# A fifth channel tile whose numerator ScalarE and GpSimd make, in the WKV phase of a gated transformer layer

## The chip, the cores and the metric

The kernel runs on one NeuronCore of a Trainium2 chip. The metric is the device time of one execution in microseconds (us). The engines are TensorE (PE in the profile; PEld is its weight load), VectorE (DVE), ScalarE (ACT), GpSimd (POOL) and the queue of SyncE (SP), which issues the DMAs here. They run side by side and meet at semaphores: an engine that reaches a wait stands still until the count is there, and everything queued behind it on that engine stands with it.

## The reference, cut to what matters

`x` is 8 batches x 512 positions x 1024 channels. Two parts follow each other:

```
x = x + tanh(g_xattn) * WKV(k = layernorm(x), v = ctx)
x = x + tanh(g_ffn)   * FFN(layernorm(x))      # dynamic int8 quantisation, 1024 -> 4096 -> 1024, gelu
```

WKV is a scan over the 512 positions, for each channel by itself, with decay w and first-position bonus u. The kernel computes it without the running maximum, with k shifted by a constant:

```
aa[t+1] = d * aa[t] + exp(k[t]) * v[t]         # numerator state
bb[t+1] = d * bb[t] + exp(k[t])                # denominator state
y[t]    = (aa[t] + e^u * exp(k[t]) * v[t]) / (bb[t] + e^u * exp(k[t]))
```

The FFN needs the largest absolute value of its whole input for the quantisation scale, so it can't begin before the last batch of the WKV phase is done.

## The kernel before, in words

The first phase (about 20 to 305 us) does WKV for the 8 batches. A batch is 8 steps, one for each tile of 128 channels; batches 1 and 2 stand in the body of a loop of three turns, so odd and even batches have their own instructions; batch 0 and batch 7 are written out. All engines walk through the same (batch, step) pairs, and each has a list of work in a fixed order. What a step s of batch b does:

- PE transposes exp(k)v and exp(k) of the tile into two PSUM banks, numerator in bank 2(s%2), denominator in bank 2(s%2)+1 (`kv_transpose`, L1584). It runs one step ahead, and a tile may be transposed only when the join of tile s-2, which used the same banks, is done. Tile 0 of the next batch also needs the products exp(k)v of that batch.
- DVE copies the first position (L1084 or L1088), runs two scans of 511 positions (L1072, in `scan_one`), one for the numerator, one for the denominator, and then joins the state with e^u times the term from PSUM (L1093, a scalar_tensor_tensor). For a tile in `BY_POOL` it joins the denominator only (512 elements wide); for the others it joins both (1024 wide).
- For a tile in `BY_POOL` the numerator's join is made in two parts: ACT writes e^u times the PSUM bank into one of two term buffers (`scale_num`, L841; "scale(s)" below), and POOL adds this to the scanned state (`add_state`, L616; "add(s)"). Since ACT and DVE may not read one PSUM bank at once, DVE's copy and scans of such a tile wait for scale(s) (`num_act`), and then run denominator first.
- ACT makes 1/denominator by Ln and Exp (`reciprocal`, L824 and L827; "log(s)" and "exp(s)"); POOL multiplies ("divide(s)", L635); PE adds the product to x in PSUM (L1607, L1611); ACT brings this back (`y_tiles`, L794).

Beside that the engines work on the neighbours: ACT makes sums, squares and exp(k) of batch b+1 and squares of the new x of batch b-1 (L765, L773, L789, L816), POOL the products exp(k)v (`ekv`, L628) and the coefficients of the layernorm (L600 to L607), DVE the statistics of two tiles of x in steps 0 and 1 (L1126) and the maxima of the squares of batch b-1: one in step 4, one in step 6, two in step 7 (L1162).

Orders that matter below. ACT, at the start of its step s, does scale(s+1) if that tile is in `BY_POOL`, and then log(s), work of its own for the neighbours, exp(s); scale(0) of the next batch stands at the start of step 7. POOL, at its step s, does add(s) first, then in steps 0, 1, 5 and 6 two products exp(k)v, in step 3 the coefficients of the layernorm, and then divide(s).

The two term buffers are shared out in turn: entry i of `BY_POOL` has buffer i % 2 (`term_at`). `term_free(b, s)` is the count of adds that scale(s) waits for, so that the buffer is free again. With four entries, tiles 0 and 5 have buffer 0, and tiles 2 and 7 buffer 1. So scale(0) of a batch waits for add(5) of the one before. In the last batch tile 7 is done in halves by another function, and not by ACT and POOL.

Of the kernel before, what the change touches and what calls it, by code (L numbers as in the profile page):

```python
# [59 lines left out]
def flamingo_wkv_ffn(nc, x, ctx, g_xattn, g_ffn, time_decay, time_first, w1, b1, w2, b2, out):  # L60
# [30 lines left out]
    with ExitStack() as es:  # L91
# [177 lines left out]

        RAMP_GELU = G0 * NTB  # L270
        LAST = NB - 1
        BY_POOL = (0, 2, 5, 7)

        HT = T // 2

        def by_pool(s, last):
            return s in BY_POOL and not (last and s == NC - 1)

        def split_before(n_batch, s):

            return len(BY_POOL) * n_batch + sum(k < s for k in BY_POOL)

        def term_at(s):
            return BY_POOL.index(s) % 2

        def term_free(n_batch, s):

            i, n = BY_POOL.index(s), len(BY_POOL)
            back = 2 if i > 1 else i + 1 + (n - 1 - i) % 2
# [32 lines left out]
        with nc.Block() as block:  # L322
# [249 lines left out]
            def _(pool):  # L572
# [57 lines left out]
                def divide(b, n, s):  # L630
                    pool.wait_ge(recip, n + 1)
                    if s in BY_POOL:
                        pool.wait_ge(num_pool, split_before(b, s) + 1)
# [113 lines left out]
            def _(act):  # L747
# [88 lines left out]
                def scale_num(b, s):  # L836

                    n = NC * b + s
                    act.wait_ge(kv_T, n + 1)
                    ge(act, num_pool, term_free(b, s))  # L840
                    nc.scalar.activation(TERM[:, term_at(s), :], bank(2 * (s % 2)), ACT.Identity, scale=eu[:, s:s + 1]  # L841
                                         ).then_inc(num_act, 1)
# [19 lines left out]
                def batch(b, gen_next, par, first, last):  # L862
                    for s in range(NC):
                        if s < NC - 1:
                            if by_pool(s + 1, last):
                                scale_num(b, s + 1)
                        elif not last and 0 in BY_POOL:
                            scale_num(b + 1, 0)
# [979 lines left out]
```

## Time and profile before

| what | before |
|---|---|
| median of 3 runs | 1175.02 us (1174.62 to 1176.34) |
| the profiled execution, its own time | 1176.87 us |
| its span, first to last instruction | 1175.1 us |
| busy over the span: PE, DVE, ACT, POOL | 1061.1, 904.1, 637.5, 444.5 us |
| L1093, joins | 63.6 us, 63 instructions |
| L841, scales | 21.3 us, 31 instructions |
| L616, adds | 39.5 us, 31 instructions |

How to read it: busy time is a sum over the whole span, and PE leads it since the FFN is nearly all matmuls. The first phase is another matter: there PE is idle for a quarter of the time and DVE, ACT and POOL carry it. In rows of the trace, L1093 is line 1093 of the kernel; "[0.62 <-ACT arena L841]" says that the engine sat idle for 0.62 us before this instruction, and that an instruction of line 841 on ACT ended the wait. On ACT the next instruction often starts some 0.1 us before the one ahead has ended in the record.

### The profile page before, as it was taken

The numbers are of one execution on the slowest core, as the hardware profiler recorded it, in microseconds if no ns is written. First come the engines' busy times: TensorE is split into PE (matmuls) and PEld (weight loads), VectorE is DVE, ScalarE is ACT, GpSimd is POOL, SyncE is SP. The second block draws the span as 40 slices with busy tenths as digits, with TensorE's granted clock in tenths as the row PEclk, the third lists the DMA queues.
The fourth block names the chain that finished last, engine by engine and source line by source line (L and its number), as shares of the span: only waits on it lengthen the run. The fifth ranks groups of instructions, "written<-read, shape, count | busy, mean of one in ns | idle before, by whom it ended". The sixth has DMA issues, their size and how long they took to land.

```text
span 1175.1 us, 18423 instructions
## 1 busy us (share of the span) xinstructions
PE 1061.1 (90%) x5431; PEld 579.0 (49%) x5431; DVE 904.1 (77%) x1177; ACT 637.5 (54%) x984; POOL 444.5 (38%) x404
## 2 busy tenths in 40 slices
PE   2877766766899999999999999988999999999998
PEld 1766666665654444444444444433444444444443
DVE  5899999999987656564655555798887888878883
ACT  5799999996886333333333333354544454344530
POOL 2787788778212322332323244502211131112211
PEclk9999889999999999999999999999999999999999
DMA  7334544531178999989898979996777777677753
GB/s 286 144 146 148 207 185 172 214 143 72 72 181 242 283 303 317 299 259 291 240 295 242 299 220 302 247 312 227 249 250 256 280 266 242 248 271 284 243 193 107
DMA packets 196386, 271.53 MB, mean 231 GB/s; under 512 B 83024, under 2 KB 148608, under 8 KB 194560
## 3 DMA queue, kind: packets, MB, share of 16 engines
q1 hardware_dynamic: 196352, 271.12, 70.0%
q8 instruction: 16, 0.26, 0.1%
q14 instruction: 18, 0.15, 0.0%
HBM read 151.54 MB, written 100.66 MB: 215 GB/s over the span
## 4 chain that ended last, share of the span: by engine, by line
PE 67%; DVE 12%; issue 9%; ACT 6%; POOL 3%; DMA 2%; SPq 1%; ACTq 0%; DVEq 0%; POOLq 0%
PE psum L1730 29%; PE psum L1761 27%; DVE arena L1072 5%; PE psum L1774 4%; PE psum L1674 4%; DVE arena L1093 2%; DVE bns L1126 1%; PE psum L1584 1%; DMA arena<-arena 1%; ACT arena L794 1%; ACT arena L789 1%; ACT arena L824 1%; PE psum L1681 1%; ACT arena L841 1%; DMA arena<-h_spill 1%
## 5 line engine op out<-in xcount | busy, mean ns | idle before, releaser
L1730 PE MATMUL psum<-arena 128*128 128x512 bf16 x1776 | 383.6, 379 | 0.0
L1761 PE MATMUL psum<-arena 128*128 128x512 f16 x1520 | 332.6, 380 | 3.8 <-DVE psum L1511 3.1
L1730 PEld LDWEIGHTS psum<-arena 128*128 128x128 bf16 x1776 | 173.8, 98 | 209.3
L999 ACT ACTIVATE arena<-psum,cols,sc 128x1024 f32<-128x1024 f32 x111 | 133.6, 1204 | 253.0 <-PE psum L1730 238.0
L1761 PEld LDWEIGHTS psum<-arena 128*128 128x128 f16 x1520 | 148.8, 98 | 185.0 <-DVE psum L1511 3.6
L1367 DVE TENSOR_REDUCE hmax<-arena 128x1024 f32 (+1 forms) x111 | 133.9, 1217 | 124.6 <-ACT arena L999 124.2
L1020 ACT ACTIVATE arena<-arena,one 128x1024 f32<-128x1024 f32 x125 | 152.5, 1237 | 87.8 <-DMA arena<-h_spill 85.0
L738 POOL TENSOR_TENSOR arena<-arena 128x1024 f32<-128x1024 f32 x32 | 83.8, 2627 | 290.7 <-DMA arena<-x_spill 282.4
L1584 PE MATMUL psum<-identf,arena 128*128 128x128 f32 x505 | 77.8, 303 | 93.7 <-DVE arena L1093 55.5
L1449 DVE TENSOR_SCALAR arena<-arena 128x1024 f16<-128x1024 f32 x128 | 115.1, 903 | 41.3 <-ACT arena L1020 41.3
L1072 DVE TENSOR_TENSOR_SCAN arena<-dec,psum 128x511 f32<-128x511 f32 x126 | 146.0, 1200 | 0.0
L1584 PEld LDWEIGHTS psum<-identf,arena 128*128 128x128 f32 x505 | 63.0, 155 | 102.5 <-DVE arena L1093 61.3
L584 POOL TENSOR_SCALAR arena<-arena,iw 128x1024 f32<-128x1024 f32 x32 | 35.8, 1119 | 172.7 <-DVE sc L1298 172.7
L635 POOL TENSOR_TENSOR arena<-arena 128x512 f32<-128x512 f32 x63 | 80.2, 1273 | 44.0 <-ACT arena L827 43.5
L628 POOL TENSOR_TENSOR arena<-arena 128x512 f32<-128x512 f32 x60 | 75.2, 1276 | 0.0
L586 POOL TENSOR_SCALAR arena<-arena 128x1024 f16<-128x1024 f32 (+1 forms) x64 | 68.0, 1062 | 12.5 <-POOL arena L584 12.5
L1611 PE MATMUL psum<-tgi,arena 128*128 128x128 f32 x504 | 70.7, 286 | 0.3 <-POOL arena L635 0.2
L1611 PEld LDWEIGHTS psum<-tgi,arena 128*128 128x128 f32 x504 | 68.0, 203 | 3.2 <-POOL arena L635 1.0
L584 POOL TENSOR_SCALAR arena<-arena,one 128x1024 f32<-128x1024 f32 x32 | 40.7, 1271 | 74.6 <-DVE one L1148 62.3
L1607 PE MATMUL psum<-arena,identf 128*128 (+1 forms) x256 | 67.2, 410 | 0.0
L1027 ACT ACTIVATE psum<-psum 128x512 f32<-128x512 f32 x16 | 9.3, 582 | 105.7 <-PE psum L1774 105.7
L1774 PE MATMUL psum<-arena 128*128 128x512 f16 x272 | 61.9, 379 | 3.4 <-DVE arena L1449 2.7
(163 smaller groups left out, 1257.5 us busy)
## 6 DMA issues: line engine op xcount, KB each, us to landing
arena<-h_spill SPq DMA_DIRECT2D x128, 512.0 KB, 4.5
h_spill<-arena SPq DMA_DIRECT2D x112, 512.0 KB, 4.4
arena<-in_L_ffn_w_dram SPq DMA_DIRECT2D x36, 512.0 KB, 4.7
arena<-in_ctx_dram SPq DMA_DIRECT2D x16, 1024.0 KB, 11.5
x_spill<-arena SPq DMA_DIRECT2D x8, 2048.0 KB, 6.6
arena<-x_spill SPq DMA_DIRECT2D x32, 512.0 KB, 5.3
out_dram<-arena SPq DMA_DIRECT2D x30, 512.0 KB, 2.7
arena<-in_x_dram SPq DMA_DIRECT2D x7, 2048.0 KB, 7.9
```

The source lines that it names most:

```text
L635: nc.gpsimd.tensor_tensor(nd[:, 0, :], nd[:, 0, :], nd[:, 1, :], ALU.mult).then_inc(y_ready, 1)
L738: nc.gpsimd.tensor_tensor(X2B[tt], X2B[tt], BROW, ALU.add).then_inc(x2b_ok, 1)
L999: nc.scalar.activation(HST[slot].rearrange("p (a s) -> p a s", a=2), psum[:, 2 * (slot % 2):2 * (slot % 2) + 2, :], ACT.Gelu, scale=sc1[:, ...
L1020: nc.scalar.activation(h_part(B, q8), h_part(B, q8), ACT.Identity, scale=ish, bias=magic_c).then_inc(hn_ready, 1)
L1072: nc.vector.tensor_tensor_scan(out=state[:, a, 1:T], data0=dec[:, s:s + 1].to_broadcast([P, T - 1]), data1=kv[:, a, 0:T - 1], initial=0.0, ...
L1367: nc.vector.tensor_reduce(hmax[:, bass.ds(RAMP_GELU + g, 1)], HST[slot], axis=AX, op=ALU.max, apply_absolute_value=True).then_inc(h_max, 1)
L1449: nc.vector.tensor_scalar(dst.rearrange("p t i s -> p i t s"), h_part(B, q8).rearrange("p i (t s) -> p i t s", t=2), -MAGIC, None, ALU.add ...
L1584: last = nc.tensor.transpose(dst(i), src(i), ident)
L1611: last = nc.tensor.matmul(y_at(t, p)[:, at:at + P], nd_at(s)[:, 0, t * P:(t + 1) * P], TGI, start=False, stop=True, skip_group_check=True)
L1730: last = nc.tensor.matmul(bank(2 * (slot % 2) + h), W1S[jj][:, c, :], xqT(2 * tg_ + h)[:, c, :], start=(c == 0), stop=(c == NC - 1))
L1761: last = nc.tensor.matmul(bank(k), lhs[:, i, :], rhs[:, i, :], start=(i == 0 and not onto), stop=(i == KH - 1), skip_group_check=onto)
L1774: last = nc.tensor.matmul(bank(0), lhs[:, i, :], rhs[:, i, :], start=(i == 0 and not onto), stop=(i == KH - 1), skip_group_check=onto)
```

## The change

One more entry in the list of tiles whose numerator ACT and POOL join:

```diff
-        BY_POOL = (0, 2, 5, 7)
+        BY_POOL = (0, 2, 4, 5, 7)
```

All functions follow the list. Tile 4 of each of the 8 batches gets a scale(4) on ACT (at the start of its step 3, before log(3)) and an add(4) on POOL (at the start of its step 4, before divide(4)). DVE's join of tile 4 gets 512 wide instead of 1024, its scans run denominator first, and they wait for scale(4). The entries are now five, so `term_at` and `term_free` give other results: tiles 0, 4 and 7 have buffer 0, tiles 2 and 5 have buffer 1. An odd number of entries makes the last tile of a batch and the first of the next take the same buffer: scale(0) of a batch now waits for add(7) of the batch before.

## Rows read from the trace of the kernel before

**Rows 1.** The page's slices: busy tenths of the span in 40 slices, 29.4 us each.

```profile
DVE  5899999999987656564655555798887888878883
```

**Rows 2.** Windows: stretch, its length, PE, PEld, DVE, ACT, POOL busy us (x instructions), PEclk, DMA share, GB/s.

```profile
200.00:235.00 35.00, 25.52 (x160) 23.17 (x160) 34.03 (x43) 33.94 (x82) 27.39 (x31) 0.90 0.48 180
270.00:305.00 35.00, 23.50 (x168) 20.50 (x167) 33.80 (x50) 23.48 (x68) 22.86 (x22) 0.95 0.15 61
```

**Rows 3.** Groups of DVE by form, 60 to 300 us: busy us, mean ns | idle before.

```profile
L1093 DVE SCALAR_TENSOR_TENSOR arena<-psum,eu,arena 128x1024 f32<-128x1024 f32 x28 | 36.0, 1284 | 1.0
L1093 DVE SCALAR_TENSOR_TENSOR arena<-psum,eu,arena 128x512 f32<-128x512 f32 x26 | 18.9, 726 | 0.0
```

**Rows 4.** The chain of waits, 139 to 160 us: start us, us, what.

```profile
139.30 1.29 DVE arena L1093
...
153.09 0.57 ACT arena L841
...
156.00 0.73 DVE arena L1093
```

**Rows 5.** Timeline of DVE: start us, us, line, operation [idle before <-releaser].

```profile
55.16 0.16 DVE L1084 COPY arena<-psum 128x2 f32<-128x2 f32 x1 [2.51 <-ACT arena L841]
...
153.69 0.16 DVE L1084 COPY arena<-psum 128x2 f32<-128x2 f32 x1 [0.62 <-ACT arena L841]
...
158.90 0.16 DVE L1084 COPY arena<-psum 128x2 f32<-128x2 f32 x1
...
173.89 1.28 DVE L1093 SCALAR_TENSOR_TENSOR arena<-psum,eu,arena 128x1024 f32<-128x1024 f32 x1
...
262.51 0.15 DVE L1084 COPY arena<-psum 128x2 f32<-128x2 f32 x1
```

**Rows 6.** Timeline of ACT: scales, logs and exps at the joints of the batches.

```profile
54.44 0.69 ACT L841 ACTIVATE arena<-psum,eu 128x512 f32<-128x512 f32 x1 [3.60 <-PE psum L1584]
...
87.98 0.69 ACT L841 ACTIVATE arena<-psum,eu 128x512 f32<-128x512 f32 x1
...
97.48 0.72 ACT L824 ACTIVATE arena<-arena,lsc 128x512 f32<-128x512 f32 x1 [0.45 <-DVE arena L1093]
...
106.17 0.73 ACT L824 ACTIVATE arena<-arena,lsc 128x512 f32<-128x512 f32 x1 [0.73 <-DVE arena L1093]
...
123.66 0.69 ACT L841 ACTIVATE arena<-psum,eu 128x512 f32<-128x512 f32 x1 [0.97 <-PE psum L1584]
...
140.62 0.72 ACT L824 ACTIVATE arena<-arena,lsc 128x512 f32<-128x512 f32 x1 [0.19 <-DVE arena L1093]
...
144.56 0.70 ACT L841 ACTIVATE arena<-psum,eu 128x512 f32<-128x512 f32 x1
145.13 0.73 ACT L824 ACTIVATE arena<-arena,lsc 128x512 f32<-128x512 f32 x1
...
152.96 0.70 ACT L841 ACTIVATE arena<-psum,eu 128x512 f32<-128x512 f32 x1
...
155.27 0.74 ACT L827 ACTIVATE arena<-arena,lbi 128x512 f32<-128x512 f32 x1
...
158.14 0.69 ACT L841 ACTIVATE arena<-psum,eu 128x512 f32<-128x512 f32 x1 [0.99 <-PE psum L1584]
...
175.21 0.72 ACT L824 ACTIVATE arena<-arena,lsc 128x512 f32<-128x512 f32 x1 [0.31 <-DVE arena L1093]
```

**Rows 7.** Timeline of POOL: divides (L635) and adds (L616).

```profile
53.58 1.26 POOL L616 TENSOR_TENSOR arena<-arena 128x512 f32<-128x512 f32 x1
...
144.15 1.28 POOL L635 TENSOR_TENSOR arena<-arena 128x512 f32<-128x512 f32 x1
147.25 1.27 POOL L635 TENSOR_TENSOR arena<-arena 128x512 f32<-128x512 f32 x1 [1.82 <-ACT arena L827]
...
156.09 1.28 POOL L635 TENSOR_TENSOR arena<-arena 128x512 f32<-128x512 f32 x1 [0.17 <-ACT arena L827]
157.33 1.28 POOL L616 TENSOR_TENSOR arena<-arena 128x512 f32<-128x512 f32 x1
```

## The prediction

> **What bounds the kernel now.** I went from the coarse views to the fine ones. The page's slices show where the edited code runs and that DVE is 90% busy or more there, in slices 3 to 11 of 29.4 us each [rows 1]. That invites the reading "DVE bounds, so each us taken from it is a us won". The windows spoil it: of 35.00 us in the middle of the phase DVE is busy 34.03 and ACT 33.94; POOL has room at 27.39. Only in the last batch is ACT slack (23.48) with DVE still full (33.80) [rows 2]. So there are two full engines, and the question is which is waited for at each place.
>
> The chain of waits answers it: it leaves DVE at the end of a 1024-wide join at 140.59, stays on ACT up to scale(7), and is back on DVE's join at 156.00 [rows 4]. The timelines name the joints. ACT waits 0.19 us for join(3), then log(3) starts at 140.62 [rows 4, 6]. From there ACT runs without a wait to scale(7), 152.96 to 153.66; DVE had idled 0.62 us for it and starts tile 7 at 153.69 [rows 5, 6]. (That idle stands before tile 7's copy in six batches running, 0.61 to 0.62 each; one is shown.) From 153.69 DVE runs nearly without a wait through tiles 7, 0, 1, 2 and 3 of the next batch, whose join(3) ends at 175.17; ACT's log(3) waits for it till 175.21 [rows 5, 6]. One turn of the loop of waits is thus
>
> ACT log(3) to scale(7), 140.62 to 152.96 = 12.34; DVE tile 7 to join(3) with the scale ahead of it, 152.96 to 175.21 = 22.25; sum 34.59 us.
>
> The measured period agrees: DVE's copy of tile 0 stands at 55.16 in batch 1 and 262.51 in batch 7, 207.35 us for six batches, 34.56 each [rows 5].
>
> **The change part by part.**
>
> *DVE's join(4) gets narrow.* 1284 ns become 726 [rows 3], 0.56 us less in each of 8 batches, 4.5 us in all. But join(4) lies between join(3) and tile 7, the stretch in which DVE is not on the loop: what it saves there lengthens its 0.62 us wait for scale(7). Worth 0 in batches 1 to 6. In batch 7 ACT is slack and DVE full [rows 2]: worth 0.56. In batch 0 I take 0.1 (bounds 0 and 0.56).
>
> *ACT's scale(4).* One more ACTIVATE of 128x512 from PSUM. Its like takes 0.57 from start to next start (144.56 to 145.13) [rows 6]. It stands before log(3), the instruction at which the loop enters ACT, so it is hidden only by ACT's wait there: 0.73 in one batch, 0.19 in the next, 0.31 in the one after [rows 6] (two more have 0.44 and 0.57), each to be taken 0.10 longer, by which neighbours overlap.
>
> *The new wait for add(7).* Scale(0) of the next batch now writes the buffer that add(7) reads. Today add(7) starts at 157.33 and ends at 158.61 [rows 7]; scale(0) starts at 158.14 [rows 6]. It would start at about 158.69 (0.08 for the signal; such hops take 0.04 to 0.12 here). Behind scale(0) on ACT are log(7) and exp(k) of the next batch, and DVE's tile 0 waits for its end. DVE is ready for tile 0 at 158.90 [rows 5], so scale(0), which must start 0.76 ahead of that copy, would have had until 158.14: it is late by 0.55, and DVE with it. In the batch before, scale(0) is at 123.66 and the same sum applies; where ACT comes without a wait, at 87.98 [rows 6], ACT loses more than DVE, which again loses about 0.5. What is more, add(7) is itself tied to ACT: scale(7) at 152.96, exp(6) at 155.27, divide(6) at 156.09 after a POOL wait of 0.17 for that exp, add(7) from 157.33 [rows 6, 7].
>
> *The sum.* With both, the loop no longer passes through DVE's tiles 7 to 3. Three parts, all ACT and POOL:
> - scale(0) to log(3): 123.66 to 140.62 is 16.96; less the wait (0.19 + 0.10), plus 0.57: 17.24. Next batch: 158.14 to 175.21 is 17.07, less 0.41, plus 0.57: 17.23. The other parity: 87.98 to 106.17 is 18.19, less both its waits (0.45 + 0.73 + 2 x 0.10; the first also goes, since DVE is now less far behind), plus 0.57: 17.38. I take 17.3. DVE's way from scale(0) to the end of join(3) is 0.76 + (175.17 - 158.90) = 17.03, so DVE comes first and log(3) waits for ACT.
> - log(3) to scale(7): 12.34, as before.
> - scale(7) through exp(6), divide(6), add(7) to scale(0): 158.69 - 152.96 = 5.73.
>
> Sum 35.37 us, against 34.56: +0.81 a batch. It turns six times between scale(0) of batch 1 and of batch 7: +4.9. The first joint, batch 0 to 1, has add(7) end at 54.84 where scale(0) started at 54.44 [rows 6, 7]: +0.48. Less 0.56 in batch 7 and 0.1 in batch 0: +4.7 us in all. After the phase nothing is touched, and the FFN waits for the last batch, so the shift goes through whole: 1176.87 becomes 1181.6 for the profiled execution. That execution was 1.85 above the median; on the median's scale 1175.02 + 4.7 = 1179.7.
>
> *What else the edit issues.* DVE's copy and scans of tile 4 wait for scale(4), which in the new order ends at 16.7 + 0.7 = 17.4 after scale(0), while DVE is there at 17.0: some 0.4 of idle, no loss, since scale(5), scale(7) follow ACT as today. Uncovered, it is 0.4 a batch. POOL's add(4), 1.27 to 1.28 us like its kin [rows 7], goes between divide(3), ended at 145.43, and divide(4), which waits for its exp from 145.43 to 147.25, 1.82 us [rows 7]: covered with 0.5 to spare. Uncovered it would push divide(4) and, POOL being busy from 147.25 to 155.92, add(7) by up to 1.28 a batch. No DMA and no matmul is added.
>
> *A page against the rows.* The rows have two engines at 97% and one at 78% in the same window. The Trainium skill, "Perfetto Trace Analysis", "Optimizing Scalar/DVE Operations", says that with DVE saturated, moving work to ScalarE or GpSimd may make sense, and under "Identifying the Most-Contended Engine" that the engine with the highest occupancy comes first. By that rule DVE's 4.5 us would be won; it gives rival A, and the rows on the chain speak against it. The row behind my forecast is the idle before tile 7's copy, right behind the work that is taken away [rows 5].
>
> **The rivals.**
> - *A, faster: DVE bounds.* If DVE's order decides every batch and ACT and POOL have cover for a scale and an add, 8 x 0.56 = 4.5 us go: 1170.5. For it: DVE at 97%, and only 0.8 to 1.1 us of idle a batch. Against: the 0.62 before tile 7 stands right behind the shortened join, and ACT's loop. It decides if the waits before scale(0) and log(3) could take 0.57 and the add(7) hop were under 5.2 us.
> - *B, same: add(7) doesn't hold scale(0).* If it is early enough, only scale(4) counts, where it sticks out of the wait: 0.57 less (0.19 + 0.10) is 0.28, less (0.31 + 0.10) is 0.16, and 0.03 or nothing in the others, 0.1 on average, x 6 = 0.6, less the 0.66 won in batches 0 and 7: 1175.0. Against: add(7) ends after scale(0)'s start at each of the seven joints (53.58 and 157.33 are two of these adds [rows 7]).
> - *C, slower still: the new work isn't covered.* DVE's 0.4 at tile 4 or a part of add(4) adds to the loop, 0.4 to 0.6 a batch x 6 = about 3: 1182.8. For it: POOL has only 0.17 of slack at divide(6). Against: 0.5 to spare at divide(4).
>
> **How the numbers follow.** Chances: forecast 0.68 (its own range 1177.5 to 1181.5, from a loop of 35.0 to 35.6), A 0.08, B 0.13, C 0.11. About 0.2%, 2.35 us, is what a measurement here tells from no change. Below it on the fast side lies A: 0.08. Within it lie B and the low tail of the forecast, 0.15. Slower: 0.77. The range for 8 in 10 leaves out A and the far part of C: 1175.0 to 1182.5.
>
> **What would show it.** In the trace after: the joins at 726 ns in five tiles of eight; copies of tile 0 35.3 to 35.4 us apart; scale(0) with an idle of 1.4 to 1.7 us before it, ended by POOL's L616; DVE's copy of tile 0 waiting about 0.5 for L841, that of tile 4 0.4 more, that of tile 7 still 0.6; no wait of ACT for join(3). I am wrong if scale(0) isn't waiting for L616, or if the period stays at 34.6. If the period is under 34.3, A was right.

## The result, and the profile after

| | before | after |
|---|---|---|
| median, 6 runs each | 1174.91 us (1174.62 to 1176.34) | 1179.34 us (1176.70 to 1180.08) |
| ratio after / before | | 1.0032, 95% interval 1.0022 to 1.0042 |
| the profiled execution | 1176.87 us, span 1175.1 | 1180.08 us, span 1178.3 |

The change costs 4.4 us by the medians. The forecast was 1179.7, slower. The DVE groups by form (60 to 305 us) and a window of the changed kernel first; the columns are those of [rows 3] and [rows 2].

```profile
L1093 DVE SCALAR_TENSOR_TENSOR arena<-psum,eu,arena 128x1024 f32<-128x1024 f32 x21 | 27.0, 1284 | 0.7
L1093 DVE SCALAR_TENSOR_TENSOR arena<-psum,eu,arena 128x512 f32<-128x512 f32 x33 | 23.9, 726 | 0.0
L1084 DVE COPY arena<-psum 128x2 f32<-128x2 f32 x33 | 5.3, 161 | 11.9 <-ACT arena L841 11.7
200.00:235.00 35.00, 26.93 (x161) 24.43 (x160) 32.77 (x42) 33.45 (x81) 27.76 (x32) 0.85 0.48 180
```

Before, the group of the copies that wait for a scale was this:

```profile
L1084 DVE COPY arena<-psum 128x2 f32<-128x2 f32 x26 | 4.1, 159 | 3.9 <-ACT arena L841 3.7
```

Seven joins of 1284 ns in this stretch became joins of 726 ns, as meant, and DVE is busy 32.77 us of 35 instead of 34.03 [rows 2]. Over the turns of the loop none of it is won: DVE now waits 11.7 us for ACT's scales, where it waited 3.7. The work went away and more waiting than that took its place.

The timeline of ACT, one turn of the loop (compare [rows 6]):

```profile
155.11 0.70 ACT L841 ACTIVATE arena<-psum,eu 128x512 f32<-128x512 f32 x1
...
157.43 0.74 ACT L827 ACTIVATE arena<-arena,lbi 128x512 f32<-128x512 f32 x1
...
160.78 0.69 ACT L841 ACTIVATE arena<-psum,eu 128x512 f32<-128x512 f32 x1 [1.49 <-POOL arena L616]
...
177.50 0.69 ACT L841 ACTIVATE arena<-psum,eu 128x512 f32<-128x512 f32 x1
178.09 0.71 ACT L824 ACTIVATE arena<-arena,lsc 128x512 f32<-128x512 f32 x1
...
190.43 0.70 ACT L841 ACTIVATE arena<-psum,eu 128x512 f32<-128x512 f32 x1
...
196.10 0.69 ACT L841 ACTIVATE arena<-psum,eu 128x512 f32<-128x512 f32 x1 [1.49 <-POOL arena L616]
```

Scale(0) at 160.78 waits 1.49 us for POOL's add(7). Scale(4) is new at 177.50, and log(3) behind it at 178.09 waits for nobody. Scale(7) is at 190.43, and the next scale(0) at 196.10 waits for add(7) again. The timeline of POOL up to the scale(0) at 160.78 (compare [rows 7]):

```profile
147.20 1.27 POOL L616 TENSOR_TENSOR arena<-arena 128x512 f32<-128x512 f32 x1
149.40 1.27 POOL L635 TENSOR_TENSOR arena<-arena 128x512 f32<-128x512 f32 x1 [0.93 <-ACT arena L827]
...
158.24 1.28 POOL L635 TENSOR_TENSOR arena<-arena 128x512 f32<-128x512 f32 x1 [0.18 <-ACT arena L827]
159.47 1.27 POOL L616 TENSOR_TENSOR arena<-arena 128x512 f32<-128x512 f32 x1
```

Add(7) starts at 159.47 and ends at 160.74; 0.04 us later scale(0) starts. Add(4) at 147.20 fits in ahead of divide(4), which still waits 0.93 us for its exp. The timeline of DVE (compare [rows 5]) shows where the waits went:

```profile
55.55 0.16 DVE L1084 COPY arena<-psum 128x2 f32<-128x2 f32 x1 [2.94 <-ACT arena L841]
...
161.50 0.16 DVE L1084 COPY arena<-psum 128x2 f32<-128x2 f32 x1 [0.37 <-ACT arena L841]
...
178.23 0.16 DVE L1084 COPY arena<-psum 128x2 f32<-128x2 f32 x1 [0.57 <-ACT arena L841]
182.75 0.16 DVE L1084 COPY arena<-psum 128x2 f32<-128x2 f32 x1 [0.37 <-ACT arena L841]
191.16 0.16 DVE L1084 COPY arena<-psum 128x2 f32<-128x2 f32 x1 [0.62 <-ACT arena L841]
...
267.56 0.16 DVE L1084 COPY arena<-psum 128x2 f32<-128x2 f32 x1 [0.47 <-ACT arena L841]
```

These are tile 0 of batch 1, tiles 0, 4, 5 and 7 of batch 4, and tile 0 of batch 7. From 55.55 to 267.56 are 212.01 us, 35.34 a batch, against 34.56 before.

Behind the phase the shift is carried along. The rows of one line each, before and after: the first large matmuls of the FFN, with their duration (min/median/max, ns) and the first and last start.

```profile
L1681 PE MATMUL psum<-arena x64: 272/273/282, 317.5 to 326.6; 128*128 128x256 bf16 x64
```

```profile
L1681 PE MATMUL psum<-arena x64: 272/273/283, 321.9 to 331.0; 128*128 128x256 bf16 x64
```

They start 4.4 us later. The two spans differ by only 3.2: the other 1.2 us lie behind the phase, where nothing was changed, and differ from run to run. The profiled execution of before lay 1.96 us above its median and that of after 0.74 above its own: 3.2 + 1.96 - 0.74 = 4.4.

### The profile page after: what moved, and what is told of

Its sections match the earlier page's. It is cut to its first block, busy times and chain, and to the rows that moved or that the text cites. A ratio compares the mean times of both kernels' runs of the same rounds, so it can differ in the third digit from the quotient of the medians.

```text
span 1178.3 us, 18487 instructions
## 1 busy us (share of the span) xinstructions
PE 1069.5 (91%) x5431; PEld 586.7 (50%) x5431; DVE 902.2 (77%) x1177; ACT 641.4 (54%) x992; POOL 457.0 (39%) x412
## 4 chain that ended last, share of the span: by engine, by line
PE 66%; issue 10%; DVE 10%; POOL 8%; DMA 3%; ACT 2%; POOLq 0%; SPq 0%; DVEq 0%; ACTq 0%
PE psum L1730 29%; PE psum L1761 27%; PE psum L1774 4%; PE psum L1674 4%; DVE arena L1072 4%; POOL arena L616 3%; POOL arena L635 2%; POOL arena L628 2%; DVE bns L1126 1%; DMA arena<-arena 1%; DVE arena L1093 1%; PE psum L1584 1%; DMA x_spill<-arena 1%; ACT arena L1020 1%; PE psum L1681 1%
## 5 line engine op out<-in xcount | busy, mean ns | idle before, releaser
L1584 PE MATMUL psum<-identf,arena 128*128 128x128 f32 x505 | 81.9, 314 | 87.3 <-DVE arena L1093 52.5
L1584 PEld LDWEIGHTS psum<-identf,arena 128*128 128x128 f32 x505 | 66.6, 161 | 95.2 <-DVE arena L1093 57.4
L635 POOL TENSOR_TENSOR arena<-arena 128x512 f32<-128x512 f32 x63 | 80.5, 1278 | 41.6 <-ACT arena L827 40.7
L1607 PE MATMUL psum<-arena,identf 128*128 (+1 forms) x256 | 70.5, 425 | 0.0
```

What stands on the lines that cost most here:

```text
L635: nc.gpsimd.tensor_tensor(nd[:, 0, :], nd[:, 0, :], nd[:, 1, :], ALU.mult).then_inc(y_ready, 1)
L1584: last = nc.tensor.transpose(dst(i), src(i), ident)
```

## The experiments

All are timed against the kernel before on the same chip, with periods from their traces: DVE's copy of tile 0 in batch 7 less that in batch 2, by five. Batch 1 to 2 is left out here, since where the first joint changes it belongs to the start; by this measure before is 34.58 where six batches give 34.56. "Ratio" is to before.

| kernel | list, what differs | median us | ratio, 95% interval | period us |
|---|---|---|---|---|
| before | 0 2 5 7 | 1174.9 to 1175.3 | 1 | 34.58 |
| after | 0 2 4 5 7 | 1179.34 | 1.0032, 1.0022 to 1.0042 | 35.34 |
| only_the_wait | before, scale(0) waits for add(7) | 1178.73 | 1.0032, 1.0020 to 1.0044 | 35.07 |
| two_buffers_kept | after, without that wait | 1175.24 | 1.0000, 0.9991 to 1.0008 | 34.60 |
| narrow_join4_only | before, join(4) half as wide | 1174.45 | 0.9998, 0.9989 to 1.0006 | 34.58 |
| tiny_add4 | after, add(4) one column | 1180.16 | 1.0046, 1.0030 to 1.0062 | 35.34 |
| tiny_scale4 | after, scale(4) four columns | 1176.70 | 1.0013, 1.0004 to 1.0022 | 34.95 |
| tile4_for_5 | 0 2 4 7 | 1171.76; again 1171.44 | 0.9977, 0.9968 to 0.9986; 0.9969, 0.9960 to 0.9978 | 34.25 |
| tile3_for_5 | 0 2 3 7 | 1177.29 | 1.0028, 1.0016 to 1.0039 | 35.01 |
| five_with_tile3 | 0 2 3 5 7, tiles 7 and 0 share no buffer | 1177.70 | 1.0021, 1.0012 to 1.0030 | 35.07 |
| five_with_tile1 | 0 1 2 4 7, tiles 7 and 0 share no buffer | 1170.37 | 0.9969, 0.9957 to 0.9981 | 33.96 |

The single runs of one kernel lie up to 5.4 us apart (before from 1172.80 to 1178.17 in one set; the medians of its sets 1174.91 to 1175.26), so where the question is tenths of a us a batch the period in the trace decides.

**What is the narrow join worth?** (narrow_join4_only)

```diff
-                    part = slice(1 if s in BY_POOL else 0, 2)
+                    part = slice(1 if s in BY_POOL or s == 4 else 0, 2)
```

> The kernel before, but DVE's join of tile 4 takes the denominator only, and nobody adds the bonus term to that tile's numerator (left out of the computation). This is the change's gain on DVE without any of its costs. My theory: join(4) stands where DVE then waits for scale(7); that wait grows from 0.62 to about 1.2 us in batches 1 to 6 and only the last batch gains, 0.56 us, with up to 0.1 in batch 0: 1174.2 to 1174.5. Rival 'DVE bounds': 8 x 0.56 = 4.5 us less, 1170.4.

Measured 1174.45 us, period unchanged. The timeline of DVE in that kernel:

```profile
141.96 0.75 DVE L1093 SCALAR_TENSOR_TENSOR arena<-psum,eu,arena 128x512 f32<-128x512 f32 x1
...
144.33 0.16 DVE L1084 COPY arena<-psum 128x2 f32<-128x2 f32 x1 [0.49 <-ACT arena L841]
...
152.72 0.16 DVE L1084 COPY arena<-psum 128x2 f32<-128x2 f32 x1 [0.62 <-ACT arena L841]
...
157.93 0.15 DVE L1084 COPY arena<-psum 128x2 f32<-128x2 f32 x1
```

The first row is the join in its half width; the next copy, of tile 5, now idles 0.49 us for scale(5). In the loop the gain is worth nothing, and rival A falls: the narrow join with no cost on ACT or POOL doesn't bring 4.5 us. In batch 7, outside the loop, it is won: from tile 0's copy to tile 7's are 31.68 us there, against 32.21 before. But the idle grew in front of tile 5 and not, as the prediction had it, in front of tile 7, where it is still 0.62.

**The wait alone, and the rest without it.** In only_the_wait nothing is computed otherwise than before:

```diff
-            back = 2 if i > 1 else i + 1 + (n - 1 - i) % 2
+            back = 1 if i == 0 else 2
```

> The kernel before with its four tiles and nothing moved; only scale(0) waits for one add more, add(7) of the batch before, which its buffer doesn't need. My theory: the loop becomes log(3) to scale(7) 12.34, scale(7) to scale(0) 5.7, scale(0) to DVE's join(3) 17.03, sum 35.1 us instead of 34.56, so +0.5 a batch and +0.4 at the first joint: 1178.0 to 1178.8. Rival 'ACT alone': no change, 1174.9, as no work is added and ACT has 1 us of idle a batch.

two_buffers_kept is the changed kernel with another allotment:

```diff
+        TERM_OF = {0: 0, 2: 1, 4: 0, 5: 1, 7: 1}
...
-            return BY_POOL.index(s) % 2
+            return TERM_OF[s]
...
-            back = 2 if i > 1 else i + 1 + (n - 1 - i) % 2
+            back = next(k for k in range(1, 2 * n) if TERM_OF[BY_POOL[(i - k) % n]] == TERM_OF[s])
```

> The changed kernel with five tiles, but the buffers handed out so that tile 7 and the next tile 0 never share one: tiles 0 and 4 have buffer 0, tiles 2, 5 and 7 buffer 1; scale(0) then waits for add(4) of the batch before, long done. My theory (the wait for add(7) lengthens the loop at every joint): the hop from scale(7) to scale(0) falls from 5.67 back to 5.2 us, what stays is the part of scale(4) that sticks out before log(3), period 34.6 to 34.8 us, time 1174.3 to 1175.7, named 1175.0. Rival 'ACT alone' (the loss is ACT's added 0.57 us and a busy loop, the shared buffer only moves the idle time): 1178 to 1179.3, as the change. Rival 'DVE bounds and only the buffer hid it': about 1170.5.

Both times and both periods came out as my theory had them. ACT and DVE in only_the_wait, scale(7), scale(0) and tile 0:

```profile
153.74 0.70 ACT L841 ACTIVATE arena<-psum,eu 128x512 f32<-128x512 f32 x1
159.41 0.69 ACT L841 ACTIVATE arena<-psum,eu 128x512 f32<-128x512 f32 x1 [1.49 <-POOL arena L616]
...
160.13 0.16 DVE L1084 COPY arena<-psum 128x2 f32<-128x2 f32 x1 [0.38 <-ACT arena L841]
```

and ACT in two_buffers_kept (L843 is its scale), scale(7) and scale(0):

```profile
152.20 0.70 ACT L843 ACTIVATE arena<-psum,eu 128x512 f32<-128x512 f32 x1
...
156.47 0.69 ACT L843 ACTIVATE arena<-psum,eu 128x512 f32<-128x512 f32 x1
```

With the wait the hop from scale(7) to scale(0) takes 5.67 to 5.69 us in every turn. Without it it takes 4.27 here, with no idle before scale(0), and up to 5.17 in turns where scale(0) waits for PE; I had expected 5.2. (Scale(7) has to wait for add(5) in this allotment, the buffer being the same; no idle stands before it.) So the wait alone makes +0.49 us a batch (35.07 - 34.58), the scale with the narrow join +0.02, and both +0.76: more than their sum by a quarter of a us. The reason is in ACT's waits for DVE between scale(0) and log(3), which are the cover for the 0.57 us of scale(4). Before, they add up to 1.18, 0.19, 0.31, 0.89 and 1.01 us in batches 2 to 6; in only_the_wait, where scale(0) is held up and ACT comes later, 0.51, 0.16, 0.28, none and 0.27 are left. So scale(4) is nearly hidden alone, and sticks out behind the wait. Rival "ACT alone" falls with both kernels.

**Which engine bounds at divide(4)?** The page's chain of the changed kernel gives POOL 8% of the span and ACT 2%, and it runs over the coefficients, divide(3) and add(4):

```profile
145.97 1.28 POOL arena L635
147.25 1.24 POOL arena L616
...
149.40 0.49 POOL arena L635
```

tiny_add4 has add(4) act on `[:, 0:1]` instead of 512 columns.

> The changed kernel, but POOL's add(4) treats one column instead of 512 (the rest of the term is left out), so that some 1.1 us of POOL's work go in each batch. The chain of waits of the changed kernel runs over POOL here (divide(2), the coefficients, divide(3), add(4), divide(4)), which would make POOL the bound. My theory: divide(4) waits 0.93 us for ACT's exp(4) behind add(4), so ACT is what bounds there: no change, 1179.0 to 1179.5. Rival 'POOL bounds': 1.1 us a batch and more, 1172 to 1174.

The period is 35.34 us, the same as with the whole add. The add itself fell to 0.20 us, and divide(4) waits that much longer for ACT:

```profile
148.93 1.27 POOL L637 TENSOR_TENSOR arena<-arena 128x512 f32<-128x512 f32 x1 [2.02 <-ACT arena L829]
```

POOL doesn't bound there; its work in this piece can shrink by 1.1 us and nothing moves. The gap between 148.49 and 149.40 in the chain above is the wait for ACT's exp(4), and that is the row to go by. The median, 1180.16, is 0.7 us above my range, from six runs of 1177.69 to 1182.26; it is in any case not lower.

**The size of scale(4).** tiny_scale4 has it write `[:, 0:4]`.

> The changed kernel with five tiles and the shared buffer, but ACT's scale(4) writes 4 columns instead of 512 (the rest of the term is left out), so that some 0.4 to 0.5 us of ACT's work go ahead of log(3) in each batch and everything else stays. My theory: the way from scale(0) to log(3) falls from 17.3 us to DVE's 17.03, where ACT waits for join(3) again: 0.25 a batch, 1.5 to 1.8 us in all, 1177.5 to 1178.2. Rival 'the wait for add(7) is the whole loss': no change, 1179.3. Rival 'ACT bounds all along': 0.45 a batch, 1176.4.

```profile
159.19 0.69 ACT L842 ACTIVATE arena<-psum,eu 128x512 f32<-128x512 f32 x1 [1.49 <-POOL arena L616]
...
175.92 0.26 ACT L842 ACTIVATE arena<-psum,eu 128x4 f32<-128x4 f32 x1
176.11 0.72 ACT L824 ACTIVATE arena<-arena,lsc 128x512 f32<-128x512 f32 x1
```

Measured 1176.70: under my range by 0.8. From scale(0) to log(3) are 16.92 us here, where I had taken DVE's 17.03 as the floor; that number came from a batch with a wait of 0.29 us ahead of DVE's L1140, which is 0.16 in this kernel. 0.1 a batch is 0.6 us of the miss. The period, 34.95, says 0.39 us a batch for 508 of scale(4)'s 512 columns in the presence of the wait. "The wait is the whole loss" falls. My step "where ACT waits for join(3) again" was wrong, and the rival "ACT bounds all along" (1176.4) was the better one here: the 4-column scale takes 0.40 us less of ACT, from start to next start, and the period falls by nearly all of it. Log(3) shows no wait of ACT in any batch, though in this one join(3) ends within 0.1 us of its start, so not much more could have been won.

**Another place for the fourth tile.** If place decides and not sums, then the same amount of work laid elsewhere should gain. tile4_for_5:

```diff
-        BY_POOL = (0, 2, 5, 7)
+        BY_POOL = (0, 2, 4, 7)
```

> Four tiles again, but 4 instead of 5: the list is (0, 2, 4, 7). DVE, ACT and POOL do the same amount of work as before; what moves is one scale, from between log(3) and scale(7), where ACT is waited for, to the place ahead of log(3). My theory (place decides, not sums): the ACT leg falls from 12.34 to 11.77 us, DVE's leg stays 22.2 and some of it is taken by scale(4), period 34.1 instead of 34.56 us, time 1171.8 to 1173.0. Rival 'the sums of busy time decide': 1175, no change.

1171.76 and, in a second set, 1171.44 us: faster than both kernels, with a period of 34.25 where I expected 34.1. ACT from log(3) to scale(7) takes 11.84 us (11.77 expected), and behind it:

```profile
103.66 0.72 ACT L824 ACTIVATE arena<-arena,lsc 128x512 f32<-128x512 f32 x1
...
115.50 0.69 ACT L841 ACTIVATE arena<-psum,eu 128x512 f32<-128x512 f32 x1
...
120.13 0.73 ACT L824 ACTIVATE arena<-arena,lsc 128x512 f32<-128x512 f32 x1
124.49 0.72 ACT L824 ACTIVATE arena<-arena,lsc 128x512 f32<-128x512 f32 x1 [0.17 <-DVE arena L1093]
...
129.30 0.72 ACT L824 ACTIVATE arena<-arena,lsc 128x512 f32<-128x512 f32 x1 [0.45 <-DVE arena L1093]
```

These are log(3) and scale(7), then log(7), log(0) and log(1): now ACT is the one that waits, and DVE's wait ahead of tile 7 is gone.

The turns of the loop hold only half of this gain. From tile 0 of batch 1 to tile 0 of batch 7 this kernel needs 205.78 us, 1.6 less than before; the rest lies at the first joint. From tile 0 of batch 0 to tile 0 of batch 1 are 33.18 us before, and here 30.99 (31.59 in the second set). Scale(0) waits less for PE there than the 3.60 us before [rows 6]:

```profile
51.86 0.69 ACT L841 ACTIVATE arena<-psum,eu 128x512 f32<-128x512 f32 x1 [1.44 <-PE psum L1584]
```

In the second set it is 2.05. The transposes of tile 0 need POOL's products of the coming batch, and with the old list add(5) stands ahead of the last four of them. That this is the reason is argued from the order; no run parts it from the rest.

**Tile 3, twice missed.** tile3_for_5 has the list (0, 2, 3, 7), five_with_tile3 has (0, 2, 3, 5, 7) with buffers {0: 0, 2: 1, 3: 0, 5: 1, 7: 1}.

> Four tiles, the list (0, 2, 3, 7). As with tile 4 for 5 the ACT leg log(3) to scale(7) falls to 11.77 us, and this time the narrow join is in DVE's leg too. My theory: then DVE's own sum, about 34.0 us a batch, or ACT with the late transpose of tile 0 (33.4 to 34.2) is the bound: 1171.3 to 1172.8. Rival 'the sums of busy time decide': 1175.

> Five tiles (0, 2, 3, 5, 7), tile 3 and not 4 added, with buffers such that tile 7 and the next tile 0 share none. The join that gets narrow now lies in DVE's leg (tiles 7, 0 to 3), ACT does 0.57 us more. My theory: ACT's own way round is the bound, 17.3 + 12.34 + 4.3 to 5.2 us = 33.9 to 34.8: 1171.5 to 1175, named 1173.5. Rival 'DVE bounds': 0.56 x 8 = 4.5 us less, 1170.7. Rival 'five tiles are too many for ACT wherever they lie': 1175 as with tile 4.

Both came out slower than before. Tile 2's and tile 3's copies on DVE in tile3_for_5, and ACT's scale(3) with log(2) behind it:

```profile
133.47 0.16 DVE L1084 COPY arena<-psum 128x2 f32<-128x2 f32 x1
137.55 0.16 DVE L1084 COPY arena<-psum 128x2 f32<-128x2 f32 x1 [1.05 <-ACT arena L841]
```

```profile
136.83 0.69 ACT L841 ACTIVATE arena<-psum,eu 128x512 f32<-128x512 f32 x1
137.40 0.73 ACT L824 ACTIVATE arena<-arena,lsc 128x512 f32<-128x512 f32 x1
```

I had priced the join and the ACTIVATE and left out the wait that a tile of the list can bring: DVE stands 1.05 us before tile 3, until scale(3) at 136.83 is done. ACT comes to its step 2 late, behind the sums and squares of step 1. This wait takes the place of the 0.62 us before tile 7, which are gone, and the 0.56 won at join(3) are given back at join(5), which is wide in this list: 35.01 - 34.58 = 0.43, and 1.05 - 0.62 = 0.43. In five_with_tile3 the same wait is 1.05 to 1.34 us, and the 0.62 before tile 7 stays. The change under study has the same wait (0.57 before tile 4), but after join(3), off the loop.

**A fifth tile that pays.** five_with_tile1 has the list (0, 1, 2, 4, 7) with buffers {0: 0, 1: 1, 2: 0, 4: 1, 7: 1}, and ran beside tile4_for_5_again.

> Five tiles (0, 1, 2, 4, 7): the set with 4 for 5, and tile 1 added, with buffers such that tile 7 and the next tile 0 share none. With 4 for 5 it is ACT that waits for DVE (0.17 and 0.45 us a batch before log(0) and log(1)), so DVE leads. Scale(1) would start where log(0) starts now, some 0.3 us before DVE comes to tile 1, and end some 0.4 us after it. My theory (DVE leads, and loses 0.4 waiting for scale(1) to win 0.56 at the join; ACT's own round with one more scale is 17.9 + 11.8 + 4.3 = 34.0 us against a period of 34.25): 0 to 0.25 us a batch, 1170.3 to 1171.8. Rival 'DVE's sum decides': 0.56 a batch more, 1167.5 to 1168.5. Rival 'ACT can't carry a fifth tile': 1173 or more.

> The same kernel as tile4_for_5, the list (0, 2, 4, 7), on the same chip as five_with_tile1 so that the two can be compared: 1171.8 us, 1171 to 1172.5.

1170.37 us, period 33.96, where 34.0 was ACT's own round; 0.29 us a batch less than tile4_for_5, where I had given at most 0.25. Of the two, the median is 1.1 us lower, though with the same ratio to before and overlapping intervals; the periods, 33.96 and 34.25, part them more clearly. Against before the turns of the loop hold 2.4 of the 4.6 us won, and the first joint is shorter here too (30.33 us from tile 0 to tile 0). The rows of ACT (L843 scales, L826 logs), scale(1), log(0), scale(2), log(1):

```profile
89.50 0.71 ACT L843 ACTIVATE arena<-psum,eu 128x512 f32<-128x512 f32 x1
90.08 0.75 ACT L826 ACTIVATE arena<-arena,lsc 128x512 f32<-128x512 f32 x1
...
93.75 0.70 ACT L843 ACTIVATE arena<-psum,eu 128x512 f32<-128x512 f32 x1
94.32 0.74 ACT L826 ACTIVATE arena<-arena,lsc 128x512 f32<-128x512 f32 x1
```

Neither log waits for DVE any more: the two waits of tile4_for_5 (0.17 and 0.45) are filled by scale(1). Where I had said that DVE would lose 0.4 us before tile 1, it loses nothing there, but 0.68 before tile 4.

## Why the prediction was right, point by point

- *Two full engines, and the loop of waits.* Right. It was this reading, and not the busy shares, that gave the sign. narrow_join4_only shows that of the 4.5 us saved on DVE only the last batch's part is worth anything. Rival B falls with only_the_wait; rival C falls with tiny_add4 and with tile 4's 0.57 us of idle, which lengthen no turn of the loop.
- *The three legs.* Forecast 17.3 + 12.34 + 5.73 = 35.37; measured (160.78 to 178.09, to 190.43, to 196.10) 17.31 + 12.34 + 5.67 = 35.32, over six batches 35.34. The third leg was too long by 0.06, of which 0.04 is the hop from POOL to ACT: I allowed 0.08 and it took 0.04.
- *First joint and both ends.* Forecast +0.48 at the first scale(0), less 0.1 in batch 0; tile 0 of batch 1 is 0.39 late (55.55 for 55.16), so the sum of the two was met. Tile 0 of batch 7 is 5.05 late, the FFN's first matmuls 4.4: batch 7 gives back 0.6, forecast 0.56.
- *What stands before DVE's copies.* Tile 0: 0.37, forecast 0.5. Tile 4: 0.57, forecast 0.4; I had DVE there 17.03 us after scale(0), and with 0.16 instead of 0.29 us of wait before L1140 it is there after 16.9. Tile 7: 0.62, forecast 0.6. Missed: tile 5, 0.37. The time saved at join(4) is lost one tile later, not at tile 7; this is the step "lengthens its 0.62 us wait for scale(7)", and its cause is that scale(5) too comes from ACT after log(3). It changes no sum, since both lie between join(3) and tile 7.
- *Add(4) covered on POOL.* Right: 0.93 us of wait are left ahead of divide(4) (0.5 forecast; ACT's logs come later than I had reckoned relative to POOL's coefficients), and tiny_add4 shows that its size is free.
- *The costs as a sum.* I added the wait and the part of scale(4) that sticks out as legs of one loop, which is right. They can't be priced one by one and added: they cost 0.49 and 0.02 alone, 0.76 together.
- *The Trainium skill's rule.* The Trainium skill's "Perfetto Trace Analysis", "Identifying the Most-Contended Engine", would have the engine of highest occupancy relieved first; here that engine was relieved by 0.56 us a batch and the kernel got slower. Its advice under "Optimizing Scalar/DVE Operations" to offload from a saturated DVE holds in five_with_tile1 (0.29 us a batch for the fifth tile, against tile4_for_5) and not in the change: the same amount of work is offloaded, and the places of the tiles and the buffers that they share decide. Of the 1.38 us a batch between the two periods, 0.74 is the shared buffer (35.34 to 34.60 in two_buffers_kept) and 0.64 the places (34.60 to 33.96).

## What to carry to other kernels

When two engines are both full, find the places where one waits for the other and walk the loop between them: work taken from a leg that isn't on the loop is worth nothing, and a wait put on the loop costs what it makes the next engine late, not the idle time in its row (here 0.49 us a batch with 1.49 of idle). A list whose length sets how buffers rotate changes waits at its seam when its length turns odd; give each entry its buffer by hand and look who used it last. For every tile moved to a helper engine, ask three things: what it saves, what it costs the helper, and when the helper's result is there relative to the engine that will wait for it; leaving out the third is what made both tile 3 forecasts wrong.

## What the runs showed of the hardware that I had not expected

The hop from the end of POOL's add to the start of ACT's next instruction was 0.04 us, the low end of the range that I had seen. An ACTIVATE with 4 columns instead of 512 took 0.26 us in the record, and the next one started 0.19 behind its start, against 0.69 and 0.59: with under a hundredth of the columns it keeps a third of its price on ACT.
